# Eight layers of linear attention and a mixture of experts: the attention factor written as a hyperbolic tangent, with new orders of the rounds and a new order of the last normalisations

### Which function is being tuned?

```python
def _block(x, p):                      # 8 layers by lax.scan, x is (2, 2048, 128)
    q, k, v = x @ Wq + bq, x @ Wk + bk, x @ Wv + bv
    Q, K = elu(q) + 1.0, elu(k) + 1.0
    KV, Ksum = einsum('nsh,nsh->nh', K, v), sum(K, axis=1)
    Z = 1.0 / (Q * Ksum[:, None, :] + 1e-6)
    attn = gelu((Q * KV[:, None, :] * Z) @ Wo + bo)
    x = layernorm(attn + x) * ln1_s + ln1_b
    ff = gelu(gelu(x @ Wf1 + bf1) @ Wf2 + bf2)        # 128 -> 512 -> 128
    return layernorm(ff + x) * ln2_s + ln2_b
x = layernorm(x + eight_blocks(x))
# experts: router softmax over 4, the best 2, weights renormalised
hid = relu(layernorm(x @ w1[e]))                      # 128 -> 256
out = layernorm(sum over the best 2 of (hid @ w2[e]) * weight)
result = layernorm(x + out)
```

### What does the change do?

Attention's factor Q r/(1 + Q r), with r = Ksum/eps, becomes (1 + tanh((ln Q + ln r)/2))/2. The logarithm of a whole chunk (`lq`) needs no sum any more, so `lq:0` and `lq:1` stand at the end of the round before and `lq:2` at its start; ln r (`lc`, one column) is made by ScalarE and halved by GpSimd (`hl`); `th` is the tangent, which stands in gelu's table, behind the first table load. gelu's input is scaled by 0.5 instead of -1. The orders of all engines and the banks of the rounds are new. Behind the layers, the low part of z moves from VectorE to GpSimd; `bn_aggr` takes the place of seven small VectorE operations for mean and variance; the two last normalisations run tile by tile, with their roots on ScalarE (logarithm and exponential) instead of GpSimd's power; ScalarE makes the first of four products of the expert mix; the root for the router goes with those of the hidden units; the rows of the standard deviation are split before the router's gates, and the low part's matmul, the router and the turned rows stand elsewhere in PE's order.

```diff
+Q_FLOOR = 2.0 ** -62
+RATIO_FLOOR = 2.0 ** -60
...
 ROUND_TENSOR = """
-    Q:3 X1:0 X1:1 mv wo:0 wo:1 wo:2 C1:0 C1:1 S1:0 C1:2 moved S1:1 S1:2 wo:3 H:0:0 H:0:1 H:0:2 H:0:3
-    H:1:0 H:1:1 F:0:0 F:0:1 C1:3 F:0:2 F:0:3 H:1:2 H:1:3 F:1:0 S1:3 F:1:1 H:2:0 C2:0 F:1:2 F:1:3 H:2:1
-    H:2:2 H:2:3 F:2:0 S2:0 C2:1 H:3:0 H:3:1 F:2:1 F:2:2 F:2:3 H:3:2 H:3:3 K:0 S2:1 F:3:0 F:3:1 C2:2 Q:0
-    F:3:2 F:3:3 X2:3 V:0 S2:2 C2:3 K:1 Q:1 S2:3 V:1 K:2 Q:2 K:3 V:2 V:3
+    Q:3 X1:0 moved X1:1 mv wo:0 wo:1 wo:2 C1:0 S1:0 C1:1 C1:2 S1:1 S1:2 H:0:0 H:0:1 H:0:2 H:0:3 H:1:0
+    H:1:1 wo:3 F:0:0 H:1:2 F:0:1 F:0:2 F:0:3 C1:3 H:1:3 F:1:0 F:1:1 S1:3 F:1:2 H:2:0 F:1:3 H:2:1 C2:0
+    H:2:2 H:2:3 H:3:0 S2:0 C2:1 H:3:1 F:2:0 F:2:1 H:3:2 F:2:2 F:2:3 H:3:3 Q:0 S2:1 K:0 F:3:0 C2:2 F:3:1
+    F:3:2 F:3:3 V:0 X2:3 K:1 C2:3 S2:2 Q:1 S2:3 V:1 Q:2 K:2 K:3 V:2 V:3
...
 ROUND_SCALAR = """
-    eq:3 ln:0 ez:0 ln:1 ln:2 ez:1 ez:2 gelu_set ga:0 ga:1 ga:2 sq1:0 exp_set lv1:0 sq1:1 rt1:0 sq1:2
-    ln:3 ez:3 lv1:1 rt1:1 lv1:2 rt1:2 gelu_set ga:3 gh:0:0 gh:0:1 gh:0:2 gh:0:3 gh:1:0 sq1:3 sh1:3
-    gh:1:1 gf:0 gh:1:2 gh:1:3 exp_set lv1:3 rt1:3 gelu_set gh:2:0 gf:1 sq2:0 gh:2:1 gh:2:2 gh:2:3
-    exp_set lv2:0 sq2:1 rt2:0 gelu_set gh:3:0 gh:3:1 gf:2 gh:3:2 gh:3:3 exp_set lv2:1 ek:0 rt2:1 sq2:2
-    eq:0 gelu_set gf:3 exp_set lv2:2 sq2:3 rt2:2 ek:1 eq:1 lv2:3 rt2:3 ek:2 eq:2 rk:3 ek:3
+    lq:2 eq:3 lc gelu_set th:0 th:1 th:2 ga:0 ga:1 ga:2 sq1:0 exp_set lv1:0 rt1:0 sq1:1 sq1:2 lq:3 lv1:1
+    rt1:1 lv1:2 rt1:2 gelu_set th:3 gh:0:0 gh:0:1 gh:0:2 ga:3 gh:0:3 gh:1:0 gh:1:1 gh:1:2 gf:0 sq1:3 sh1:3
+    gh:1:3 exp_set lv1:3 rt1:3 gelu_set gf:1 gh:2:0 gh:2:1 sq2:0 gh:2:2 gh:2:3 exp_set lv2:0 rt2:0
+    gelu_set gh:3:0 sq2:1 gh:3:1 gh:3:2 gf:2 gh:3:3 exp_set ek:0 lv2:1 eq:0 rt2:1 sq2:2 gelu_set gf:3
+    exp_set ek:1 sq2:3 lv2:2 rt2:2 eq:1 lv2:3 rt2:3 eq:2 ek:2 lq:0 ek:3 rk:3 lq:1
 """
 LAST_SCALAR = """
-    ln:0 ln:1 ez:0 ez:1 gelu_set ga:0 ga:1 sq1:0 exp_set lv1:0 sq1:1 rt1:0 lv1:1 rt1:1 gelu_set gh:0:0
+    lc gelu_set th:0 th:1 ga:0 ga:1 sq1:0 exp_set lv1:0 sq1:1 rt1:0 lv1:1 rt1:1 gelu_set gh:0:0
...
 ROUND_VECTOR = """
-    c wos mq:3 bv sy1:2 mkq:3 hy1:2 ly1:2 pq:3 n1:0 h1:0 l1:0 n1:1 h1:1 l1:1 n1:2 h1:2 sy1:3 ly1:3 sl1:3
-    l1:2 sy2:0 hy2:0 n1:3 sy2:1 h1:3 hy2:1 ly2:1 l1:3 n2:0 sl2:1 h2:0 l2:0 sy2:2 ly2:2 n2:1 mk:0 h2:1
-    sh2:2 sl2:2 mq:0 mkq:0 l2:1 mkk:0 set_moved kv:0 n2:2 mk:1 mq:1 mkq:1 n2:3 mkk:1 mk:2 kv:1 mkk:2
-    mkk:3 mq:2 ks kse mkq:2 kv:2 kv:3
+    c wos mq:3 bv mkq:3 sy1:2 hy1:2 ly1:2 pq:3 n1:0 h1:0 l1:0 n1:1 h1:1 l1:1 n1:2 h1:2 sy1:3 l1:2 ly1:3
+    sy2:0 sl1:3 hy2:0 n1:3 h1:3 l1:3 sy2:1 hy2:1 ly2:1 n2:0 h2:0 set_moved l2:0 sl2:1 sy2:2 ly2:2 mk:0
+    mkk:0 mq:0 n2:1 h2:1 sh2:2 l2:1 sl2:2 kv:0 mk:1 mkq:0 mkk:1 n2:2 mq:1 kv:1 n2:3 mkq:1 mq:2 mk:2 mkq:2
+    mkk:2 mkk:3 ks kse kv:2 kv:3
...
-    n2:0 z:0 zh:0 zl:0 n2:1 z:1 zh:1 zl:1
+    n2:0 z:0 zh:0 n2:1 z:1 zh:1
...
-    wqkv_high hy1:3 ly2:0 wqkv_low sh2:1 wf1_high hy2:2 pq:0 wf1_low pq:1 pq:2
+    hy1:3 wqkv_high ly2:0 wf1_high wqkv_low sh2:1 wf1_low hy2:2 pq:0 pq:1 pq:2 hl
...
-FIRST_SCALAR = "ek:0 ek:1 ek:2 eq:0 ek:3 rk:3 eq:1 eq:2"
+FIRST_SCALAR = "ek:0 ek:1 ek:2 eq:0 ek:3 rk:3 eq:1 lq:0 eq:2 lq:1"
...
-    "Q:3": ("C2:3", 1), "C1:0": ("K:1", 1), "C1:1": ("V:1", 1), "mv": ("K:3", 1), "wo:0": ("K:2", 1),
...
+    "Q:3": ("V:1", 1), "C1:0": ("C2:3", 1), "moved": ("Q:1", 1), "C1:1": ("Q:2", 1), "mv": ("K:3", 1),
...
-            def ln_z(l, c):
-                act.wait_ge(Q_done[0 if l == LAST else c], l + 1)
+            def ln_q(l, c):
+                act.wait_ge(Q_done[c], l + 1)
+                nc.scalar.activation(Q[:, whole(c)], Q[:, whole(c)], ACT.Ln,
+                                     bias=q_floor[:, :]).then_inc(ln_q_done, 1)
+            def ln_ratio(l):
                 act.wait_ge(sums_step, SUM_STEPS * l + 2)
-                nc.scalar.activation(Q[:, cols(l, c)], Q[:, cols(l, c)], ACT.Ln, bias=1.0,
-                                     scale=ks_eps).then_inc(ln_z_done, 1)
-            def exp_z(l, c):
-                act.wait_ge(ln_z_done, upto(l, c))
-                nc.scalar.activation(Q[:, cols(l, c)], Q[:, cols(l, c)], ACT.Exp, scale=-1.0).then_inc(z_done, 1)
+                after(act, half_set, l)
+                nc.scalar.activation(ln_ks, ks_eps, ACT.Ln).then_inc(ln_ratio_done, 1)
+            def tanh_attend(l, c):
+                act.wait_ge(ln_q_done, upto(l, 0 if l == LAST else c))
+                act.wait_ge(half_set, l + 1)
+                nc.scalar.activation(Q[:, cols(l, c)], Q[:, cols(l, c)], ACT.Tanh, bias=half_ln,
+                                     scale=0.5).then_inc(tanh_done, 1)
 
             def gelu_attend(l, c):
                 act.wait_ge(wo_mm, upto(l, c))
                 act.wait_ge(attn_bias_set, l + 1)
                 nc.scalar.activation(y[:, cols(l, c)], bank_of("wo", l, c)[:, 0:size(l)], GELU, bias=attn_bias[:, :],
-                                     scale=-1.0).then_inc(gelu_done[0], 1)
+                                     scale=0.5).then_inc(gelu_done[0], 1)
...
+            def root_of(of, t):
+                act.wait_ge(pair_done[of], t + 1)
+                act.wait_ge(eps_set, 2)
+                nc.scalar.activation(ln_of[of][:, t:t + 1], var_of(of, t), ACT.Ln,
+                                     bias=eps_out).then_inc(ln_done[of], 1)
+                act.wait_ge(ln_done[of], t + 1)
+                nc.scalar.activation(rstd[of][:, t:t + 1], ln_of[of][:, t:t + 1], ACT.Exp,
+                                     scale=-0.5).then_inc(rstd_done[of], 1)
...
+            def begin_mix(t):
+                act.wait_ge(expert_out_mm, t + 1)
+                act.wait_ge(gate_step, 20)
+                nc.scalar.activation(mix[:, tile(t)], MIXED[t % 3][:, 0:P], ACT.Copy,
+                                     scale=gate[:, t * EXPERTS:t * EXPERTS + 1]).then_inc(mix_begun, 1)
...
                 relu(m)
+                if m >= HB - 1 - TILES and m < HB - 1:
+                    normalise_x(m - (HB - 1 - TILES))
             for t in range(TILES):
-                normalise_x(t)
+                begin_mix(t)
+                if 0 < t < TILES - 1:
+                    root_of(SUM, t - 1)
+                root_of(MIX, t)
+            root_of(SUM, TILES - 2)
+            root_of(SUM, TILES - 1)
...
-                pe.wait_ge(z_done, upto(l, c))
+                pe.wait_ge(tanh_done, upto(l, c))
...
                 nc.tensor.matmul(g[:, :], z_h[:, tile(t)], gram_h, start=True, stop=False)
-                nc.tensor.matmul(g[:, :], z_l[:, tile(t)], gram_h, start=False, stop=False)
-                nc.tensor.matmul(g[:, :], z_h[:, tile(t)], gram_l, start=False, stop=True).then_inc(gram_mm, 1)
+                nc.tensor.matmul(g[:, :], z_h[:, tile(t)], gram_l, start=False, stop=False)
+            def gram_of_low(t):
+                pe.wait_ge(z_low, t * 2 // TILES + 1)
+                nc.tensor.matmul(GRAM[t][:, :], z_l[:, tile(t)], gram_h, start=False, stop=True).then_inc(gram_mm, 1)
...
                     gram(t)
-            route()
+                for t in HALVES[part]:
+                    gram_of_low(t)
             for m in range(len(HIDDEN)):
                 expert_products(m)
                 if m == 2:
-                    turn_std()
+                    route()
+            turn_std()
...
-                nc.vector.tensor_scalar(ks_eps, ks, 1.0 / EPS_Z, None, ALU.mult).then_inc(sums_step, 1)
+                nc.vector.tensor_scalar(ks_eps, ks, 1.0 / EPS_Z, RATIO_FLOOR, ALU.mult, ALU.max).then_inc(sums_step, 1)
...
-                nc.vector.tensor_scalar(attn_bias[:, :], bank_of("mv", l)[:, 0:1], param(l, BO), None,
+                nc.vector.tensor_scalar(attn_bias[:, :], bank_of("mv", l)[:, 0:1], 0.5, param(l, BO), ALU.mult,
                                         ALU.add).then_inc(attn_bias_set, 1)
...
+            def tile_stats(of, t):
+                if of == MIX:
+                    dve.wait_ge(mix_done, (t + 1) * (EXPERTS - 1))
+                else:
+                    dve.wait_ge(sum_done, t + 1)
+                nc.vector.bn_stats(stats[of][:, 6 * t:6 * (t + 1)], mix[:, tile(t)]).then_inc(moment_step[of], 1)
+            def tile_pair(of, t):
+                dve.wait_ge(moment_step[of], t + 1)
+                nc.vector.bn_aggr(pairs_of[of][:, 2 * t:2 * t + 2],
+                                  stats[of][:, 6 * t:6 * (t + 1)]).then_inc(pair_done[of], 1)
...
+            moments_of_z(0)
+            for t in HALVES[0]:
+                variance_of_hidden(t)
+            moments_of_z(1)
+            for t in range(TILES):
+                tile_pair(Z, t)
+            variance_of_hidden(HALVES[1][0])
+            variance_of_x()
+            variance_of_hidden(HALVES[1][1])
             add_eps_of_hidden()
-            negate_mean(Z)
+            split_std()
             gates_before_exp()
-            split_std()
+            negate_mean()
             gates()
...
+            for t in range(TILES - 1):
```

(171 more changed lines are left out.)

105 lines of the change are left out of this document (34 added, 71 removed), and 21 rows, old and new, of the table ROUND_TILES.

### What does the profiler show before the change?

How to read it: one execution, slowest core, us unless ns; L and a number is a source line. 1 busy time by engine, 2 the same in 40 slices (tenths; PEclk the granted TensorE clock), 3 DMA queues, 4 the chain that set the end, 5 groups by cost and what they waited for, 6 DMA issues and landing times.

```text
span 469.7 us, 5068 instructions; the slowest of 8 cores (466.2 to 469.7 us)
## 1 busy us (share of the span) xinstructions
PE 428.1 (91%) x1451; PEld 259.1 (55%) x1451; DVE 293.4 (62%) x716; ACT 393.0 (84%) x592; POOL 82.9 (18%) x104
## 2 busy tenths in 40 slices
PE   6779999899999999999998999999999999788790
PEld 4435665366654565466654656546654566357690
DVE  2826559564686458665595556955576745843857
ACT  2479998999989999899989999899998999756150
POOL 0200112002210212001120121302120011540112
PEclk9989999999999999999999999999999999989996
DMA  8000002000170002000010001000010000000000
GB/s 226 15 1 2 0 0 68 0 0 1 38 221 0 1 0 68 1 0 1 1 67 1 1 0 42 27 0 0 2 67 0 2 0 1 0 23 1 1 1 22
DMA packets 3914, 10.62 MB, mean 23 GB/s; under 512 B 816, under 2 KB 1712, under 8 KB 3888
## 3 DMA queue, kind: packets, MB, share of 16 engines
q1 hardware_dynamic: 3312, 9.83, 6.6%
q10 hardware_dynamic: 576, 0.46, 0.7%
HBM read 10.03 MB, written 0.26 MB: 22 GB/s over the span
## 4 chain that ended last, share of the span: by engine, by line
PE 66%; ACT 16%; DVE 9%; issue 6%; DMA 1%; POOL 1%; POOLq 0%; DVEq 0%; ACTq 0%
PE bank L743 17%; PE bank L692 8%; PE bank L668 8%; PE bank L670 7%; PE bank L669 7%; PE bank L777 5%; ACT Q L520 3%; ACT y L530 3%; PE bank L761 2%; ACT hid L538 2%; ACT L579 2%; PE bank L762 2%; PE bank L909 2%; ACT Q L525 1%; DMA x<-x_dram 1%
## 5 line engine op out<-in xcount | busy, mean ns | idle before, releaser
L743 PE MATMUL bank<-hid,wraw 128*128 128x512 f32 (+1 forms) x240 | 110.8, 578 | 0.0
L1056 DVE SCALAR_TENSOR_TENSOR x<-bank,par,y 128x512 f32<-128x512 f32 (+1 forms) x60 | 43.9, 732 | 68.7 <-ACT y L559 67.8
L538 ACT ACTIVATE hid<-bank,par 128x512 f32<-128x512 f32 (+1 forms) x120 | 74.8, 678 | 2.8 <-PE bank L670 2.6
L668 PE MATMUL bank<-x_h,wf_h 128*128 128x512 f32 (+1 forms) x120 | 61.2, 510 | 0.8 <-issue 0.8
L743 PEld LDWEIGHTS bank<-hid,wraw 128*128 128x128 f32 x240 | 45.0, 189 | 29.1 <-issue 21.8
L1033 DVE SCALAR_TENSOR_TENSOR y<-x,par,y 128x512 f32<-128x512 f32 x33 | 24.7, 749 | 40.1 <-ACT y L530 22.5
L581 ACT ACT_TABLE_LOAD x37 | 47.5, 1283 | 0.7
L579 ACT ACT_TABLE_LOAD x37 | 47.5, 1283 | 0.7
L692 PE MATMUL bank<-x,wraw 128*128 128x512 f32 x92 | 43.2, 609 | 5.0 <-DVE Q L976 4.3
L670 PE MATMUL bank<-x_h,wf_l 128*128 128x512 f32 (+1 forms) x120 | 46.3, 386 | 0.0
L669 PE MATMUL bank<-x_l,wf_h 128*128 128x512 f32 (+1 forms) x120 | 46.0, 384 | 0.0
(11 more groups left out here) (212 smaller groups left out, 815.1 us busy)
## 6 DMA issues: line engine op xcount, KB each, us to landing
wraw<-w_dram SPq DMA_DIRECT2D x7, 768.0 KB, 4.8
w<-w_dram SPq DMA_DIRECT2D x2, 512.0 KB, 8.6
x<-x_dram SPq DMA_DIRECT2D x3, 256.0 KB, 8.0
wraw<-w_dram SPq DMA_DIRECT2D x1, 576.0 KB, 9.2
g_all<-row_dram SPq DMA_DIRECT2D x1, 512.0 KB, 8.8
bias_rows<-bias_dram SPq DMA_DIRECT2D x1, 512.0 KB, 9.1
x<-x_dram ACTq DMA_DIRECT2D x1, 256.0 KB, 7.0
kt<-x_dram SPq DMA_DIRECT2D x1, 256.0 KB, 3.0
```

Source lines behind the costliest of these rows:

```text
L538: nc.scalar.activation(hid[:, block_cols(l, c, j)], bank_of("H", l, c, j)[:, 0:size(l)], GELU, bias=param(l, BF1 + j)).then_inc(hid_done, 1)
L668: nc.tensor.matmul(bank, w_h, a_h, start=True, stop=False)
L743: nc.tensor.matmul(bank, raw(l, WF2 + j * P, P), hid[:, h], start=(j == 0), stop=(j == FB - 1)).then_inc(wf2_mm, 1)
L1056: nc.vector.scalar_tensor_tensor(out=(x1, x)[w][:, cols(l, c)], in0=bank_of(f"C{w + 1}", l, c)[:, 0:size(l)], scalar=param(l, (S1, S2)[w]) ...
```

### How fast was the old version?

| | before |
|---|---|
| median of the runs | 471.69 us |
| the profiled execution's own time | 471.5 us |
| span of the slowest core (core 6) in its trace | 469.7 us |
| PE busy | 428.1 us (91%) |
| ACT busy | 393.0 us (84%), of it 37 + 37 table loads inside the rounds, 95.0 us |
| DVE busy | 293.4 us (62%) |
| POOL busy | 82.9 us (18%) |
| chain that ended last | PE 66%, ACT 16%, DVE 9%, issue 6% |

### What happened to the run time?

The kernel now needs 0.54% more time.

| | before | after |
|---|---|---|
| median of 8 runs | 472.66 us | 475.04 us |
| ratio after to before | | 1.0054, 95% interval 1.0034 to 1.0074 |
| the profiled execution's own time | 471.5 us | 474.5 us |
| span of the slowest core in its trace | 469.7 us | 472.7 us (core 5) |
| core median: first to last sum over K (seven rounds) | 388.3 us | 393.3 us |

The kernel is slower by 0.5%, where 461.0 us, 2.3% less than the 471.7 us known then, was forecast. One of the eight executions of each kernel (487.4 and 490.7 us) was slower by 3%, with a lower clock on some cores, and the ratio leaves both out. The last three rows are worked out from the starts of the sum over K, of that weight load and from the spans, on all eight cores. They say where: the rounds lost 5.0 us, everything behind them gained 2.5 us.

The account below looks back on a forecast made before the run. The prediction took PE to bound the rounds, busy for 54.42 of 56 us. Gains of 5.6 + 1.2 + 4.2 = 11.0 us gave 460.7 us; it predicted 461.0 us, between 455.5 and 466.5 us.

Parts of the forecast that it names:

- 5.6 us gained in the rounds: Seven rounds between sums over K: about 0.8 us less each, from earlier gelus and some smaller gaps, 5.6 us in all.
- the way to the experts: Behind the layers: GpSimd's power for x (1.03 us) leaves the way to the standard deviations, counted as 1.2 us.
- the end: Last tile's mix and both normalisations: 8.7 us become some 13 steps of 0.35 us, about 4.5 us, so 4.2 us less.
- PE bounds the rounds: In the rounds: PE is busy 54.42 of 56 us with unchanged matmuls, so only its waits can be given back.
- The new logarithms add nothing: ScalarE in the rounds: logarithms only move, two of three out of the stretch behind K's sum; one small operation is added.
- The slack of 3.5 us: ScalarE in mid-round: busy 52.47 of 56 us, so 3.5 us of slack if new orders make PE wait.
- The three gelus: Where rounds meet: table load moves ahead of the tangents, so gelus come about 0.9 us earlier, removing most of 0.75 us.
- the 0.75 us: PE's wait where rounds meet, for the low part of chunk 2, which hangs on three gelus behind a table load.
- the other side: Rounds: late logarithm of chunk 2 or PE waiting in mid-round loses 1.8 us each, 12.6 us, giving 478.9 us; slower: 0.06.
- The other reason: Chunk 2's logarithm, ahead of Q's last exponential, ln r and the table load, waits for GpSimd's last Q; 1.8 us a round.

### Why was the prediction wrong?

It forecast 461.0 us by three terms: 5.6 us gained in the rounds, 1.2 us on the way to the experts, 4.2 us at the end. Measured, by core medians: the rounds lost 5.0 us, the way to the experts gave 1.2 us, the end 1.3 us. That the new rounds are what turned a gain into a loss is shown: with the old rounds put back and only the new end kept, the kernel took 467.9 us, 0.9% less than before.

**"PE bounds the rounds, so that a round can give back only PE's waits."** This is the step that failed, with what it left out: that new orders can also bring new waits. PE's busy time stayed (53.11 and 53.21 us a round), but its idle time grew from 1.58 to 2.38 us. The main cause of the outcome is this loss of 0.9 us in six of the seven rounds, and it has two parts.

- About 0.5 us of it is a collision, and this is shown. The new orders put GpSimd's low part of the next feed-forward weights (1.29 us) beside VectorE's low part of a square. That operation took 1.77 us instead of 0.68, and PE waited 0.93 us for it. With GpSimd's operation moved elsewhere, and nothing else, a round went from 55.6 to 55.1 us and the kernel from 475.0 to 471.8 us (1.5 us of these 3.2 are PE's clock in the last layer). Moving it to a stretch where VectorE is idle gave the same 55.1 us. In the old kernel the same collision (0.58 us of it) cost nothing, since PE reads the result 2.8 us later there.
- The cause of the other 0.4 us stays open. Without the collision PE waits 1.86 us a round, where it waited 1.57 before: 0.15 us less at the start, but 0.28 and 0.17 us in new waits late in the round, and its busy time is 0.1 us longer. These two show only when the wait of 0.93 us is gone, so that 0.48 us of it came back. The last of them ends a chain that lies on ScalarE for 12.9 us, inside a stretch of 28.6 us in which ScalarE never waits. That points to the new order of the late half, and away from ScalarE's longer work (52.32 us a round against 51.70): the tangents and the new logarithms stand outside that stretch, and ScalarE waits 1.02 us for PE just ahead of it. Work added early in a round can cost nearly its full length, though ScalarE is idle for 3.0 us of a round: in the old kernel, one gelu done twice (0.72 us more) made a round 0.63 us longer, 0.37 us of it as PE's wait right behind. In the changed kernel, without the logarithm of the ratio, 0.21 us of work at the start of a round, a round was only 0.1 us shorter. An old order put back in the late part, on PE and ScalarE alone, gave 57.0 us, so that this mixture is worse; no run put the late part back on all engines.

**"The new logarithms add nothing to ScalarE's sum beside one small operation."** Wrong by 0.4 us a round. Counted were operations, not their lengths. The median exponential of 128x512 took 615 ns, the tangent in its place 710 ns. The logarithm went from 708 to 724 ns, and the logarithm of the ratio is 208 ns. By these, 4 x 0.095 + 4 x 0.016 + 0.21 = 0.65 us, against 0.62 us in the windows. The exponential had constants as its operands, the tangent reads its bias from a tile of 128x1. The Trainium skill, page "ScalarE: Activation LUTs", section "What ACT_TABLE_LOAD costs", puts about 93 ns on each such pointer operand. The trace agrees, with 95 ns. So it is most likely the operand that was dear, not the function, though no run changed one without the other; logarithms with constants alone took 597 ns in the same trace, those with a scale read from a tile 708. The slack of 3.5 us that the prediction gave ScalarE was that of a stretch of 56 us; in one round of 54.69 us it is 3.0 us.

**"The three gelus come about 0.9 us earlier, which takes away most of the 0.75 us."** The gelus did come earlier. The first starts 1.5 us earlier against the sum over K and the last ends 0.9 us earlier. The wait of 0.75 us went, and so did those of 0.54 and 0.27 us. What failed is the conclusion. Behind the gelus stands a chain of ScalarE (square, table load of 1.28 us, logarithm, exponential), and PE now waits for its squares, 0.78 and 0.63 us. With PE's order changed there, the centring of chunk 1 ahead of the first variance, the two waits became one of 1.15 and one of 0.11 us and the kernel's time did not move (475.0 us). The waits at the start of a round fell from 1.56 to 1.41 us, not by 0.8 us.

**"The way to the experts gives 1.2 us."** The core medians say 1.2 us too (40.5 to 39.3 us), but that is in part luck: PE's clock fell on 4 of 8 cores before and on 7 of 8 after. Cores at the same level of the clock compare at 2.0 us (39.8 to 37.7, and 41.3 to 39.3), so the term was counted too small. The reason given, that GpSimd's power for x (1.03 us) leaves the path, is in the trace, and a second power of 0.99 us has left it as well.

**"The end gives 4.2 us."** This term was mis-sized, 1.3 us. The chain for the last tile was counted well: it takes 4.70 us (466.03 to 470.73) where 4.5 us was forecast and 8.7 us stood before. But it was set right behind the point at which PE delivers the last tile, 463.36 us, and it starts 2.7 us later. The four tiles start 2.55, 2.73 and 2.72 us apart, since ScalarE's first product of a tile stands in its order behind the roots of the tile before, which wait 1.5 to 1.7 us for VectorE's statistics. So the last tile starts 8.0 us behind the first, where it was 5.4 us (453.21 to 458.57) before: 4.0 us were gained on the last tile and 2.6 us lost ahead of it.

The prediction named the other side rightly in kind, that the new orders make PE wait in mid-round, at 1.8 us a round. It was 0.9 us, and with the gain behind the rounds that is the measured 475 us. The other reason it named, that the logarithm of chunk 2 waits for GpSimd's last Q, did not come: ScalarE waits there only ahead of the first round. This side was given 6 chances in 100, too few for a change that rewrote the order of every engine.

### What carries over to other kernels?

When an order of engines is rewritten, list for every GpSimd instruction what VectorE runs beside it, and keep VectorE's operations between tiles of SBUF out of that stretch, or at least those whose reader has no slack (the low part with two inputs took 1.77 us instead of 0.68 here, a scaling with one 1.54 instead of 0.49). Price a replaced function by the measured length with its operands (a bias read from a tile cost 95 ns more here than a constant one), and times the number of its calls. Work on an engine that is idle for 3 us of a 55 us round can still lengthen it: to know what it costs, do one operation twice and look at the period. The answer holds for the place of that operation, so it is read together with the waits behind it.

### What did the runs show of the hardware?

VectorE's low part, two inputs from SBUF, did not slow down in proportion beside a GpSimd operation with two. It took about as much longer as the two overlapped, from 0.68 to 1.77 us when it started 0.07 us behind and to 1.26 us when it started 0.55 us behind; both times it ended 0.54 to 0.55 us behind GpSimd's. A VectorE scaling with one SBUF input (the high part of x) was held in the same way, 1.54 us instead of 0.49. In the kernel before, VectorE operations that read a PSUM bank ran beside the same GpSimd operation at their usual 0.75 us.

PE's clock fell to 1.2 GHz in the last layer, on some cores and not on others of the same run. In the changed kernel, core 0, one stretch of 2 us behind PE's longest wait of that layer (2.43 us, up to 416.07 us, for VectorE's last product of K and V) and one later:

```profile
416.10:418.10 2.00, 2.00 (x6) 1.48 (x7) 1.33 (x3) 0.76 (x2) 1.95 (x2) 0.50 0.29 91
420.10:422.10 2.00, 1.87 (x10) 1.29 (x9) 1.40 (x3) 0.86 (x2) 0.00 (x0) 1.00 0.00 0
```

In the changed kernel, the core on which the granted clock stayed at 1.00 took 37.7 us from the last sum over K to the experts' output, cores with the stretch at 0.50 took 39.3 us. In the profiled executions it came on 7 of 8 cores of the changed kernel, on 4 of 8 of the kernel before (on one of them later in the layer), on 1 of 8 with the weights made early, on 6 of 8 with them made where VectorE is idle, and on 1 of 8 with the old rounds and the new end. So 1.5 us of what the weights made early and the old rounds gained against the changed kernel is not the work that was moved. For this reason the rounds were compared by their period, which at full clock agrees to 0.1 us on all cores. The Trainium skill, page "TensorE: Matmul & The Clock Gate", section "What's actually happening", has the gate set by how busy the engine has been recently. That fits the place where the clock fell here, but PE waited 2.4 us there on every core of the changed kernel, also on the one that kept its clock, so the wait by itself does not decide it; no run here varied it.
